# A language model tower on one core: when weight loads and the second block's gather are issued at the start

### What does this kernel compute?

```python
h = table[ids]                                   # 32 x 256 tokens, 512 wide; 4 token ids take their row from extra
ct = concat([shift_by_one_token(norm(h)), norm(h)], axis=-1)      # 1024 wide
xv = sigmoid(relu(ct @ W_act.T))                 # W_act: 512 x 1024
z = pairs(xv); z = z / cummax(abs(z))            # along the 256 tokens of a sequence
kv = cumulative_complex_product(z)
r = sigmoid(relu(ct @ W_rec.T))                  # W_rec: 512 x 1024
h = h + (kv @ W_val.T) * r ** 4
h = h + ternary(norm(h)) @ (ternary(w_ffn) + w_var).T
```

### What does the change do?

Three waits are different. SyncE issues the activation weight loads 2 and 3 only when load 1 has landed. ScalarE issues the recurrent loads 0 and 1 when activation load 2 has landed (before: loads 1 and 2), and the loads 2 and 3 when activation load 3 has landed, as before. GpSimd issues the gather of block 1 only when the D1 high half of block 0 is written.

```diff
             sp.dma_start(rows[:, :], ids[:, :]).then_inc(s_ids, 16)
-            for k in range(KT):
-                load(act_nat, w_act, k, s_wact[k])
+            load(act_nat, w_act, 0, s_wact[0])
+            load(act_nat, w_act, 1, s_wact[1])
+            sp.wait_ge(s_wact[1], 16)
+            load(act_nat, w_act, 2, s_wact[2])
+            load(act_nat, w_act, 3, s_wact[3])
             sp.dma_start(step_row[:, :], steps[:, :]).then_inc(s_steps, 16)
...
             pool.tensor_tensor(rstd[:, 1:TT:2], ve[0][:, 1:TT:2], half[:, 0, 1:TT:2], ALU.pow).then_inc(s_rstd, 1)
+            pool.wait_ge(s_hi[D1], 1)
             gather(1)
             for k in range(KT):
                 pool.wait_ge(s_wrec[k], 16)
...
             for k in range(KT):
-                act.wait_ge(s_wact[min(k + 1, KT - 1)], 16)
+                act.wait_ge(s_wact[2 if k < 2 else 3], 16)
                 load(rec_nat, w_rec, k, s_wrec[k])
```

### Where does the old version spend its time?

The page is one execution under the profiler, slowest core; times in us unless marked ns, Lnnn a source line. Parts: engine busy times, 40 slices in busy tenths (PEclk is TensorE's granted clock), DMA queues, the critical chain, the costliest instruction groups (busy, mean ns, idle before and its releaser), DMA issues.

```text
span 825.1 us, 12340 instructions
## 1 busy us (share of the span) xinstructions
PE 787.5 (95%) x4746; PEld 465.9 (56%) x4746; DVE 720.6 (87%) x1161; ACT 575.9 (70%) x580; POOL 147.7 (18%) x114
## 2 busy tenths in 40 slices
PE   1887998999999999999999999999999999999998
PEld 0646474574745647475564747556474655747443
DVE  6799898989989899988888988888988888885897
ACT  4498877687676868686785767678586767856660
POOL 6405203003121304011030201203030020000001
PEclk9999899999999999999999999999999999999999
DMA  8927321518191827536090733609168370802023
GB/s 282 184 52 198 108 53 51 107 23 212 24 190 36 178 52 167 64 107 124 26 204 1 182 49 96 134 11 191 29 137 94 90 141 1 179 1 77 1 77 127
DMA packets 152090, 83.74 MB, mean 101 GB/s; under 512 B 138352, under 2 KB 138480, under 8 KB 152032
## 3 DMA queue, kind: packets, MB, share of 16 engines
q1 hardware_dynamic: 145280, 61.99, 36.2%
q0 software_dynamic: 5664, 18.88, 9.5%
q10 hardware_dynamic: 1088, 2.10, 0.7%
HBM read 24.28 MB, written 16.78 MB: 50 GB/s over the span
## 4 chain that ended last, share of the span: by engine, by line
PE 63%; DVE 5%; ACT 3%; issue 1%; DVEq 0%; ACTq 0%
PE bank L347 20%; PE bank L408 19%; PE bank L435 14%; PE bank L449 10%; DVE chain L845 2%; ACT chain L601 0%; DVE h L1017 0%; DVE r L1009 0%; DVE chain L976 0%; DVE stats L1030 0%; DVE kv_lo L1000 0%; DVE chain L951 0%; ACT chain L627 0%; ACT chain L624 0%; DVE chain L941 0%
## 5 line engine op out<-in xcount | busy, mean ns | idle before, releaser
L347 PE MATMUL bank<-xT_hi,wact_hi 128*128 128x256 f16 x768 | 115.4, 276 | 8.4 <-DMA xT_hi<-x_hi 5.3
L271 POOL DMA_INDIRECT h<-table,rows x64 | 97.3, 1520 | 146.3 <-DMA out<-h 130.5
L347 PE MATMUL bank<-xT_lo,wact_hi 128*128 128x256 f16 x768 | 115.4, 276 | 2.8 <-DMA xT_lo<-x_lo 2.8
L347 PE MATMUL bank<-xT_hi,wact_lo 128*128 128x256 f16 x768 | 114.4, 274 | 0.0
L435 PE MATMUL bank<-wval_hi,kv_hi 128*128 128x512 f16 x256 | 98.0, 383 | 7.8 <-DVE kv_lo L1000 7.2
L408 PE MATMUL bank<-wrec_hi,xT_hi 128*128 128x512 f16 x384 | 98.6, 379 | 2.1 <-ACT bank L544 1.8
L408 PE MATMUL bank<-wrec_lo,xT_hi 128*128 128x512 f16 x384 | 98.5, 379 | 0.1
L408 PE MATMUL bank<-wrec_hi,xT_lo 128*128 128x512 f16 x384 | 98.5, 379 | 0.0
L435 PE MATMUL bank<-wval_lo,kv_hi 128*128 128x512 f16 x256 | 98.0, 383 | 0.0
L435 PE MATMUL bank<-wval_hi,kv_lo 128*128 128x512 f16 x256 | 98.0, 383 | 0.0
L449 PE MATMUL bank<-wffn_hi,q 128*128 128x512 f16 x256 | 97.0, 379 | 0.0
(11 more groups left out here) (123 smaller groups left out, 1375.0 us busy)
## 6 DMA issues: line engine op xcount, KB each, us to landing
out<-h SPq DMA_DIRECT2D x15, 1024.0 KB, 5.5
xs<-xo SPq DMA_DIRECT2D x16, 448.0 KB, 3.5
chain<-w_act SPq DMA_DIRECT2D x4, 512.0 KB, 5.8
h<-w_rec ACTq DMA_DIRECT2D x4, 512.0 KB, 6.8
h<-table,rows POOLq DMA_INDIRECT x64, 5.8
q<-w_val SPq DMA_DIRECT2D x1, 1024.0 KB, 7.4
h<-w_ffn POOLq DMA_DIRECT2D x1, 1024.0 KB, 5.9
q<-w_var POOLq DMA_DIRECT2D x1, 1024.0 KB, 6.9
```

The source lines that it names most:

```text
L271: pool.indirect_dma_start(h[:, j % SLOTS, t, :], None, table, bass.IndirectOffsetOnAxis(ap=rows[:, TT * j + t:TT * j + t + 1], axis=0),).t ...
L347: ins = pe.matmul(dst.rearrange("p (s t) -> p s t", s=NSEQ), wact[a][:, kind, k, c * P:(c + 1) * P], xT[i % 2][b][:, kind, :, k, :], start ...
```

### What were the times without the change?

| what | value |
|---|---|
| median of three runs | 825.27 us (824.87 to 826.46) |
| span of the profiled execution | 825.1 us |
| TensorE busy | 787.5 us, 95% |
| VectorE busy | 720.6 us, 87% |
| ScalarE busy | 575.9 us, 70% |
| activation weight load, first of four: issued at, issue to landing | 1.2 us, 3.7 us |
| activation weight load, last of four: issued at, issue to landing | 2.7 us, 8.6 us |
| recurrent weight loads: issued at | 7.1, 8.4, 11.3 and 11.7 us |
| block 0's gathers: issued from, issue to landing | 3.0 to 7.0 us, 6.4 to 6.9 us |
| block 1's gathers: issued from, issue to landing | 17.3 to 23.3 us, 5.2 to 10.0 us |
| transposes of block 0's E low and D3 low halves: issue to landing | 5.4 us, 9.1 us |
| D1 high half written by ScalarE | until 28.24 us |
| DMA engines busy in 20 to 36 us, 2 us at a time | 93% to over 100% |

### Did it help?

The kernel needs nearly the same time, 0.35% more.

The changed kernel takes 829.0 us (median of 8 runs, 827.94 to 829.47) against 825.17 us for the kernel before (8 runs). The ratio is 1.0035, with a 95% interval of 1.0022 to 1.0048: slower by some 0.35%, and outside the range of 823.2 to 828.0 us. The profiled execution has a span of 827.4 us, 2.3 us more than before. The two medians are 3.8 us apart. In every execution that has both figures on record, the time is about 1.8 us above the span, so the profiled execution of the kernel before was (an estimate from its span of 825.1 us) one of about 826.9 us, above its median. The traces thus account for 2.3 us; the rest of the distance between the medians stays open.

What follows compares the result with a forecast made beforehand. The kernel was taken as TensorE-bound (busy 95%), but the change acts in the first 45 us, where DMA is full and TensorE waits. Sum: -2.5 + 0.7 + about 2 = 0.2 us later, 825.5 us, range 823.2 to 828.0.

Steps and rivals of the forecast that it cites:

- Cost: about 0.7 us: At the start, VectorE's chunk maxima: chunk 3's ends near 14.0 instead of 13.25 us, delaying all that follows about 0.7 us.
- The gain of 2.5 us at TensorE: In the middle, TensorE's waits for low halves, 0.93 and 1.83 us, mostly go, gaining about 2.5 us.
- The gather starts ... near 28.5 after: At the back, block 1's gather starts when the last high half is done, near 28.5 instead of 28.24 us.
- the 42.8 us of the prediction: At the back, the recurrent product's forecast start on TensorE, near 42.8 instead of 42.59 us.
- the forecast of the issues and of the sum's end: On GpSimd, four gather issues take 5 to 8 us; the recurrent weights' sum starts near 34.5, ends near 39.3 us.
- The prediction's opposite risk: Gather slows the last low half's transpose and the sum is stretched beside VectorE: 827.5 us.

### Why was the prediction wrong?

**The main cause.** The change puts a rigid chain between the D1 high half of block 0 (the f16 upper half of the last of the three kinds of rows) and the first product with the recurrent weights: four gather issues, the 4.52 us sum of the recurrent weights on GpSimd, VectorE's last low half of the activation weights, which hardly gets on beside that sum, and TensorE's product with it. From the gather's first issue (30.93 us) to the recurrent product (45.10 us) it takes 14.17 us. SyncE's wait moves the start of this chain by 2.87 us (without it: 28.06 us), because the weights' maximum, and all behind it, comes later. It takes the load waits and the gather's wait together. With the load waits of the change alone the rows were as late, but the recurrent product came at 42.74 us (before: 42.59; ratio 1.0012, 0.9994 to 1.0031). With the gather's wait alone the chain was there, but began on time (28.25 us): the recurrent product came at 43.88 us, and that late because TensorE ran its last product before it at half pace (3.50 us instead of 1.92) (ratio 1.0004, 0.999 to 1.0018). With both, 45.10 us and 1.0035 (1.0022 to 1.0048). These intervals overlap; it is the starts in the traces that tell the kernels apart. Taking one link off the full change undid it both ways: with the gather waiting for the earlier D3 high half 42.65 us and 1.0003 (0.9985 to 1.002), with all activation loads issued at once 42.24 us and 0.9993 (0.9977 to 1.001).

**"Cost: about 0.7 us" for the later loads was mis-sized by a factor of four.** I gave the third load the 3.7 us that the unhindered first one took. It was issued at 6.3 us and needed 5.8, so its maximum began at 12.13 us and not near 9.8. From 6 to 9 us the DMA engines moved 377, 408 and 341 GB/s in successive microseconds before, and 143, 223 and 186 after. I read this as the queue running dry while the wait was answered and the new load set out; from 9 us on they moved 338 to 394 GB/s, and two of block 0's gathers, which landed at 11.3 and 14.1 us, were in flight beside it. VectorE's work is in a fixed order, so the row statistics stood behind chunk 2 though their rows were there (landed by 8.2 us), and could hide nothing; `nbias`, the bias of the first normalized rows, came 2.84 us late. The Trainium skill, DMA: Bandwidth & Descriptors, section "Queues, rings and completion order", says that each DMA engine takes turns between the queues it has work for. The trace agrees as far as it goes: with SyncE's wait alone, where a recurrent load is issued beside it, the third load's maximum began another 1.7 us later, at 13.79 us, and the kernel took 830.39 us (ratio 1.0048, 1.0025 to 1.0071).

**The gain of 2.5 us at TensorE was right in its terms and too small.** The two waits for low halves, 0.93 and 1.83 us, did go. On top of that, the second and third product took 2.44 and 1.91 us instead of 3.60 and 2.61. The pace of 1.9 us for 16 matmuls set in at the third product instead of the fourth. Either half of the change brings this: the two products took 1.91 and 1.91 us with the load waits alone, and 2.09 and 1.91 with the gather's wait alone. Together with the shorter waits this is why the load waits alone cost so little.

**The step that failed: "The gather starts ... near 28.5 after".** The prediction had everything 0.7 us later and still moved the D1 high half, after which the gather starts, by under 0.3 us. It moved with the loads, from 28.24 us to 30.65, and the gather's first issue came at 30.93. With the four issues (5.6 us), the sum then started at 36.50 and not near 34.5, and ended at 41.02 and not near 39.3 (34.5 + 4.51 would have been 39.0). The mechanism was named (the sum is what cuts off TensorE's gain), but its start was put 2.4 us too early. Against the 42.8 us of the prediction the recurrent product came 2.3 us later: 2.4 us from this step and 0.6 us from the last link (below), less 0.7 us by which the forecast of the issues and of the sum's end was too long.

**The last link is VectorE, not only ScalarE.** The prediction let ScalarE's rounding of the recurrent weights and two sigmoids follow the sum, 3.5 us in all. Measured, 4.08 us lay between the sum's end and the recurrent product, because VectorE's low half of the activation weights ended at 43.17 us, 2.15 us after the sum, and TensorE's product of 1.9 us had to follow it. So the two ways are nearly equally long: with the 3.5 us of ScalarE's way alone, the recurrent product would have come near 44.5 us (an estimate, 41.02 + 3.5; no run tests it), and VectorE's share is the last 0.6 us. The prediction's opposite risk had the stretch the wrong way round: the sum beside VectorE kept its 4.52 us, and VectorE's instruction took 5.83 us instead of 2.34.

**What stays open.** The recurrent product is 2.5 us late and the span 2.3 us longer, but the medians are 3.8 us apart (829.0 against 825.17). No trace shows where the rest is.

### What carries over to other kernels?

Before a wait is added, follow both sides of it: what the delayed work leads to on its own engine, and how much later the awaited event will be once the other edits of the same change are in. Two waits that each cost little can cost when one moves the event the other hangs on. Where a wait breaks up a queue of large loads, count the flight of the next load as it is beside the other transfers (here 5.8 us, not the 3.7 us of a load that has the queue to itself), and look whether the consumer's fixed order lets other work fill the gap.

### What did the runs show of the hardware that was not expected?

VectorE's `scalar_tensor_tensor` on two tensors in SBUF made next to no headway while a GpSimd `tensor_tensor` was running. It took 5.83 us instead of 2.34 in all three kernels in which it began 0.84 to 0.85 us after that sum, and 3.14 us where only its first 1.0 us overlapped; the sum's own time did not change (4.51 to 4.53 us). VectorE's maxima, with one input tensor, were not touched beside the same sum: two of them took 2.34 us in the kernel before, beside the sum, and 2.34 in the changed kernel, ahead of it. The Trainium skill, GPSIMD Engine Reference, section "Specifications", says that GpSimd shares its SBUF interfaces with VectorE and contends with instructions that have two SBUF inputs. The runs agree: here VectorE's instruction with two inputs came second, and it waited. The other way round, an indirect gather issue on GpSimd that began while a VectorE instruction with two input tensors was running took 1.79 to 2.07 us in the first 40 us of these kernels, and every other one 0.95 or 0.96 us (the very first 1.14), beside VectorE's maxima too. Later issues do not all follow this: one that began at 80.14 us in the kernel before, beside a VectorE `tensor_tensor` with two inputs, took 1.22 us. What sets the price is not shown.

TensorE fell to about half pace (3.50 us instead of 1.91 for 16 matmuls, granted clock 0.60 and 0.54 of full speed) after an idle time of 2.57 us with the gather's wait alone. After 2.32 us in the kernel without SyncE's wait, and after 0.98 and 1.77 us in the full change, it did not (1.92 us each time). At the start of the kernel the same half pace shows in the durations (3.60 us), though the granted clock of those stretches is given as 1.00.
